# Gated cross-attention block: x loaded a second time with features on partitions, its layernorm statistics spread through DRAM

**Profile.** The page is one execution under the profiler, slowest core; times in us unless marked ns, Lnnn a source line. Parts: engine busy times, 40 slices in busy tenths (PEclk is TensorE's granted clock), DMA queues, the critical chain, the costliest instruction groups (busy, mean ns, idle before and its releaser), DMA issues.

```text
span 381.3 us, 6234 instructions; the slowest of 8 cores (376.8 to 381.3 us)
## 1 busy us (share of the span) xinstructions
PE 370.5 (97%) x1974; PEld 316.6 (83%) x1974; DVE 278.6 (73%) x688; ACT 235.1 (62%) x563; POOL 155.0 (41%) x217
## 2 busy tenths in 40 slices
PE   6899999999999999999999999999999999999996
PEld 4577888998899897888889988888888888888885
DVE  4587868876987787547377779797877987589514
ACT  4444458887888867645568888987656343733410
POOL 1341324364446543422206543955555556160000
PEclk9899999999999999999999999999999999999999
DMA  7954544446545664343314556495167111002003
GB/s 176 329 134 112 132 87 109 98 113 168 164 108 148 174 157 123 83 110 84 83 31 110 164 140 161 96 247 162 28 176 231 37 29 28 2 0 83 29 0 111
DMA packets 29424, 43.40 MB, mean 114 GB/s; under 512 B 4176, under 2 KB 10576, under 8 KB 29392
## 3 DMA queue, kind: packets, MB, share of 16 engines
q1 hardware_dynamic: 29392, 43.01, 42.2%
HBM read 20.98 MB, written 5.24 MB: 69 GB/s over the span
## 4 chain that ended last, share of the span: by engine, by line
PE 77%; DVE 9%; DMA 5%; ACT 4%; issue 2%; SPq 1%; POOL 1%; DVEq 0%; POOLq 0%; ACTq 0%
PE job L585 16%; PE job L674 10%; PE score L682 9%; PE job L599 8%; PE out L682 8%; PE tr L631 7%; PE out L654 7%; PE score L617 4%; PE score L620 4%; DMA first_stage<-wv 2%; PE out L599 2%; DVE probs L970 2%; DVE pT L983 2%; DMA ring<-wq 2%; ACT probs L815 2%
## 5 line engine op out<-in xcount | busy, mean ns | idle before, releaser
L1184 POOL TENSOR_SCALAR probs<-probs,inv_sums 128x256 f32<-128x256 f32 (+1 forms) x128 | 67.8, 543 | 122.8 <-DVE inv_sums L977 122.8
L815 ACT ACTIVATE probs<-probs,neg_max 128x256 f32<-128x256 f32 (+1 forms) x128 | 70.7, 557 | 14.9 <-DVE neg_max L970 14.7
L970 DVE CUSTOM_DVE_ANT_0 probs<-score,band 128x256 f32<-128x256 f32 (+1 forms) x128 | 57.0, 482 | 2.8 <-PE score L620 2.0
L983 DVE TENSOR_TENSOR pT<-tr,pT 128x512 fp32r<-128x512 f32 (+1 forms) x96 | 53.1, 594 | 6.9 <-ACT pT L827 5.6
L585 PE MATMUL job<-ctxT,wqk 128*128 128x512 f32 x192 | 54.2, 419 | 1.8 <-ACT ctxT L801 1.3
L827 ACT ACTIVATE pT<-tr 128x512 fp32r<-128x512 f32 (+1 forms) x96 | 45.3, 520 | 14.7 <-PE tr L631 14.5
L585 PE MATMUL job<-xT,wqk 128*128 128x512 f32 x180 | 47.2, 399 | 0.0
L631 PE MATMUL tr<-ident,probs 128*128 128x128 f32 x320 | 43.6, 273 | 0.3 <-POOL probs L1184 0.3
L585 PEld LDWEIGHTS job<-ctxT,wqk 128*128 128x128 f32 x192 | 35.0, 196 | 9.4 <-ACT ctxT L801 1.9
L654 PE MATMUL out<-pT,v 128*128 128x256 f32 (+3 forms) x256 | 42.3, 308 | 0.0
L631 PEld LDWEIGHTS tr<-ident,probs 128*128 128x128 f32 x320 | 36.7, 140 | 3.7 <-DVE pT L983 1.0
(11 more groups left out here) (136 smaller groups left out, 624.0 us busy)
## 6 DMA issues: line engine op xcount, KB each, us to landing
k_twice<-k_hi SPq DMA_DIRECT2D x64, 128.0 KB, 3.2
q_stack<-q_parts SPq DMA_DIRECT2D x64, 128.0 KB, 2.3
heads<-out_sb SPq DMA_DIRECT2D x12, 256.0 KB, 4.1
heads_raw<-heads SPq DMA_DIRECT2D x8, 384.0 KB, 5.0
ring<-wk SPq DMA_DIRECT2D x9, 256.0 KB, 4.5
ring<-wq SPq DMA_DIRECT2D x9, 256.0 KB, 3.2
x<-x SPq DMA_DIRECT2D x8, 256.0 KB, 8.6
ring<-wo SPq DMA_DIRECT2D x8, 256.0 KB, 3.5
```

The lines of the kernel that those rows point to most:

```text
L815: act.activation(probs[:, h, score_span(i)], probs[:, h, score_span(i)], ACT.Exp, bias=neg_max[:, c:c + 1], scale=-1.0, accum_out=sums[:, ...
L970: nc.vector.tensor_tensor_reduce(out=probs[:, h, score_span(i)], in0=score_ps[h][:, 0:n], in1=band[:, at_key:at_key + n], scale=-(HEAD ** ...
L983: dve.tensor_tensor(pT[:, h, LO, first:first + n, :], tr_ps[h][:, 0:n * P].rearrange("p (n m) -> p n m", m=P), pT[:, h, HI, first:first + ...
L1184: pool.tensor_scalar(probs[:, h, score_span(i)], probs[:, h, score_span(i)], inv_sums[:, c:c + 1], 1.0, ALU.mult, ALU.mult).then_inc(norme ...
```

**Old kernel.**

| what | value |
|---|---|
| profiled execution, slowest core (6) | span 381.3 us; cores 376.8 to 381.3 |
| time | 382.06 us |
| PE busy | 370.5 us (97%) |
| DVE busy | 278.6 us (73%) |
| ACT busy | 235.1 us (62%) |
| POOL busy | 155.0 us (41%) |
| PE busy in 0:5, 5:10, 10:15 us | 2.60, 3.71, 3.40 of 5.00 each |
| PE busy in 15:20, 20:25, 25:30, 30:35, 35:40 us | 5.00, 4.76, 4.52, 5.00, 4.92 |
| ACT, high part of a 128x512 chunk (L801) | 0.63 us |
| POOL, low part of a 128x512 chunk (L1159) | 1.29 us |
| DVE, low part of the fourth ctx chunk (L934) | starts at 9.86 us, takes 0.69 us |

**Computes.**

```
x1  = x  + tanh(g_attn) * attention(layernorm(x), ctx)      # 16 heads of 64, window of +-128 keys, exact softmax
out = x1 + tanh(g_mix)  * channel_mix(layernorm(x1))        # RWKV channel mix: shift, sigmoid gate, relu^2
# x, ctx: (16, 512, 512) float32; Wq, Wk, Wv: 512 x 1024; Wo: 1024 x 512; W_r, W_k, W_v: 512 x 512
# layernorm(x) = (x - mean(x)) / sqrt(var(x) + 1e-5), over the last axis
q, k, v = layernorm(x) @ Wq, ctx @ Wk, ctx @ Wv
```

**Change tried.** x is also handed over transposed (x_t, made by the host) and loaded with features on partitions, into the room of the low part of xT. The statistics of all four tiles of a batch element are taken in one unit. GpSimd makes the four roots in one instruction. The 128 x 8 means and roots are stored to DRAM and read back as one row copied to all 128 partitions (512 KB in SBUF). VectorE then subtracts the means in one instruction over 128 x 2048 and multiplies by the roots in four of 128 x 512; ScalarE rounds each to the high part and GpSimd subtracts for the low part. The 32 transposes and their eight PSUM banks' worth of splits are gone. The order of the opening and of the loads is another.

```diff
 def startup():
...
-    out += [job("k", 0), ("stats", 0, 0), job("v", 0, 0, 0), ("stats", 0, 1), ("apply", 0, 0), split("q", 0),
-            job("v", 0, 0, 1), ("apply", 0, 1), ("stats", 0, 2), ("stats", 0, 3), split("k", 1),
-            job("x", 0, 0), job("v", 0, 0, 2), ("apply", 0, 2), ("apply", 0, 3), split("ctx", 1, 0), job("x", 0, 1),
-            job("v", 0, 0, 3), job("x", 0, 2), job("x", 0, 3), split("ctx", 1, 1), job("k", 1),
-            split("ctx", 1, 2), job("q", 0), split("ctx", 1, 3), ("stats", 1, 0), split("q", 1), ("stats", 1, 1),
-            job("v", 1, 0, 0), ("apply", 1, 0), ("stats", 1, 2), job("v", 1, 0, 1), ("apply", 1, 1), ("stats", 1, 3),
-            job("q", 1), ("apply", 1, 2)]
-    out += [("scores", 0, 0), job("x", 1, 0), ("apply", 1, 3), job("x", 1, 1), job("v", 1, 0, 2), ("scores", 0, 1),
-            job("x", 1, 2), job("x", 1, 3), job("v", 1, 0, 3), ("scores", 0, 2)]
+    out += [("stats", 0), job("k", 0), job("v", 0, 0, 0), split("q", 0), split("k", 1), ("stats", 1), job("v", 0, 0, 1),
+            split("ctx", 1, 0), job("v", 0, 0, 2), split("ctx", 1, 1), ("centre", 0), ("apply", 0, 0), ("apply", 0, 1),
+            job("v", 0, 0, 3), ("apply", 0, 2), ("apply", 0, 3), split("ctx", 1, 2), split("ctx", 1, 3), job("k", 1),
+            ("centre", 1), ("apply", 1, 0), job("v", 1, 0, 0), ("apply", 1, 1), ("apply", 1, 2), split("q", 1),
+            job("v", 1, 0, 1), ("apply", 1, 3), job("q", 0), job("v", 1, 0, 2)]
+    out += [("scores", 0, 0), job("q", 1), ("scores", 0, 1), job("v", 1, 0, 3), ("scores", 0, 2)]
     return out
...
+            def load_xt(b):
+                for d in range(DT):
+                    sp.dma_start(xt_raw[b][:, d, :], x_t[b, d]).then_inc(xt_loaded[b], 16)
+
+            def store_rows(b):
+                sp.wait_ge(rstd_ready, b + 1)
+                sp.dma_start(ln_rows[b], x_mean_rstd[b][:, :, :].rearrange("p t a -> p (t a)")).then_inc(rows_stored, 16)
+
+            def load_rows(b):
+                sp.wait_ge(rows_stored, 16 * (b + 1))
+                sp.dma_start(rows[b][:, :], ln_rows[b:b + 1].rearrange("b p a -> b (p a)").to_broadcast([P, P * TILES * 2])).then_inc(rows_loaded, 16)
...
             load_x(0)
-            for c in range(9, FIRST_STAGE + RING):
+            load_x(1)
+            for c in range(9, 11):
                 load_chunk(c)
-            load_x(1)
+            load_xt(0)
+            for c in range(11, FIRST_STAGE + RING):
+                load_chunk(c)
             double_k(0)
             for n in "kr":
                 sp.dma_start(mu[n][:, :], mu_of[n]).then_inc(small_loaded, 16)
             for i, g in enumerate((g_attn, g_mix)):
                 sp.dma_start(tanh_g[:, i:i + 1], g.rearrange("(a n) -> a n", a=1).to_broadcast([P, 1])).then_inc(small_loaded, 16)
-            for c in range(FIRST_STAGE + RING, IN_START):
+            store_rows(0)
+            load_chunk(FIRST_STAGE + RING)
+            load_rows(0)
+            load_chunk(FIRST_STAGE + RING + 1)
+            load_xt(1)
+            store_rows(1)
+            for c in range(FIRST_STAGE + RING + 2, IN_START):
                 load_chunk(c)
+            load_rows(1)
             stack_q(0)
...
                     if name == "q":
-                        pe.wait_ge(job_done, job_value(("x", b, TILES - 1)))
+                        pe.wait_ge(x_done, DT * (b + 1))
...
+            def x_hi_part(b, d):
+                act.wait_ge(x_scaled, DT * b + d + 1)
+                act.activation(xT[b][:, HI, d, :], xt_raw[b][:, d, :], ACT.Copy).then_inc(x_hi, 1)
...
+            def row_of(b, a):
+
+                return rows[b][:, :].rearrange("q (p t a) -> q a t p", t=TILES, a=2)[:, a:a + 1, :, :]
+
+            def centre(b):
+                dve.wait_ge(xt_loaded[b], 16 * DT)
+                dve.wait_ge(rows_loaded, 16 * (b + 1))
+                xt = xt_raw[b][:, :, :].rearrange("q d (t p) -> q d t p", p=P)
+                dve.tensor_tensor(xt, xt, row_of(b, 0).to_broadcast([P, DT, TILES, P]), ALU.subtract).then_inc(x_centred, 1)
+
+            def ln_apply(b, d):
+                dve.wait_ge(x_centred, b + 1)
+                xt = xt_raw[b][:, d:d + 1, :].rearrange("q d (t p) -> q d t p", p=P)
+                dve.tensor_tensor(xt, xt, row_of(b, 1), ALU.mult).then_inc(x_scaled, 1)
...
+            def x_lo_part(b, d):
+                pool.wait_ge(x_hi, DT * b + d + 1)
+                pool.tensor_tensor(out=xT[b][:, LO, d, :], in0=xt_raw[b][:, d, :], in1=xT[b][:, HI, d, :].bitcast(F32),
+                                   op=ALU.subtract).then_inc(x_done, 1)
```

More of the change, by code:

```diff
@@ L228, in last_step_with, with program @@
     return max(s for s in range(len(STEPS)) if weights_for(chunk[0], s) == chunk)
-def program(nc, x, ctx_t, g_attn, g_mix, wq, wk, wv, wo, mix_w, mu_of, out):
+def program(nc, x, x_t, ctx_t, g_attn, g_mix, wq, wk, wv, wo, mix_w, mu_of, out):
+    ln_rows = nc.dram_tensor("ln_rows", (BATCHES, P, TILES * 2), F32, kind="Internal").ap()
     heads = nc.dram_tensor("heads", (BATCHES, TILES, P, PAIRS - KEPT, P), F32, kind="Internal").ap()
@@ L281, in program @@
         neg_max, sums, inv_sums = (small(n, [P, 2 * TILES]) for n in ("neg_max", "sums", "inv_sums"))
-        minus_half = small("minus_half", [P, 1])
+        minus_half = small("minus_half", [P, TILES])
         stats, mean_var = small("stats", [P, TILES, 6]), small("mean_var", [P, TILES, 2])
         var_eps, rstd = small("var_eps", [P, TILES]), small("rstd", [P, TILES])
+        x_mean_rstd = [small(f"x_mean_rstd{b}", [P, TILES, 2]) for b in range(BATCHES)]
         mu = {n: small(f"mu_{n}", [P, DT]) for n in "kr"}
@@ L295, in program @@
         second_x = at("second_x", 144 * KB, [P, TILES, D])
-        first_xn = at("first_xn", 164 * KB, [P, TILES, D])
-        second_xn = [at(f"second_xn{i}", o, [P, D]) for i, o in enumerate((174 * KB, OUT_SB, OUT_SB + N * 4))]
+        xt_raw = [at(f"xt_raw{b}", (40 + 16 * b) * KB, [P, DT, N]) for b in range(BATCHES)]
+        rows = [at("first_rows", 164 * KB, [P, P * TILES * 2]), at("second_rows", OUT_SB, [P, P * TILES * 2])]
         wo_p = [at("wo_first_parts", 80 * KB, [P, 2, PAIRS // 2, D], F32R),
@@ L330, in program @@
         small_loaded, small_done, tanh_done = sem("small_loaded"), sem("small_done"), sem("tanh_done")
-        ln_step, rstd_ready, x_normed = sem("ln_step"), sem("rstd_ready"), sem("x_normed")
+        ln_step, rstd_ready = sem("ln_step"), sem("rstd_ready")
+        rows_stored, rows_loaded, xt_loaded = sem("rows_stored"), sem("rows_loaded"), [sem(f"xt_loaded{b}") for b in range(BATCHES)]
+        x_centred, x_scaled, x_hi, x_done = sem("x_centred"), sem("x_scaled"), sem("x_hi"), sem("x_done")
         q_stacked, k_doubled = sem("q_stacked"), sem("k_doubled")
@@ L387, in job_parts @@
         def job_parts(what):
[L389 to L392, removed]
             if what[0] == "v":
@@ L407, in v_bank @@
             return mix_ps[t] if part == 0 else tr_ps[0]
-        def xn_tile(b, t):
-            return first_xn[:, t, :] if b == 0 else second_xn[t % 3][:, :]
         def heads_of(s):
@@ L554, in bank_free @@
                     pe.wait_ge(job_done, before[-1] + 1)
[L556 to L562, removed]
             def project_qk(what, half):
@@ L733, in _ @@
                     which, half = what
-                    if which[0] == "x":
-                        turn_x(which)
-                    elif which[0] == "v":
+                    if which[0] == "v":
                         project_v(which)
@@ L823, in turned_hi @@
                     act.wait_ge(split_by_pool, len([c for c in CHUNKS[:FIRST_STAGE] if c in BY_POOL]))
-                    act.wait_ge(x_normed, BATCHES * TILES)
+                    act.wait_ge(rstd_ready, BATCHES)
                 for h in range(2):
@@ L880, in _ @@
                     job_hi_part(what[0])
+                elif kind == "apply":
+                    x_hi_part(*what)
                 elif kind == "turn":
@@ L945, in job_lo_part @@
                     dve.tensor_tensor(dst[LO], bank, dst[HI].bitcast(F32), ALU.subtract).then_inc(job_done, 1)
[L947 to L961, removed]
+            def ln_stats(b):
+                n = (2 * TILES + 1) * b
+                for t in range(TILES):
+                    dve.wait_ge(x_loaded[b][t], 16)
+                    dve.bn_stats(stats[:, t, :], x_tile(b, t)).then_inc(ln_step, 1)
+                wait_alone(dve, ln_step, n + TILES, dve_passed)
+                for t in range(TILES):
+                    dve.bn_aggr(x_mean_rstd[b][:, t, :], stats[:, t, :]).then_inc(ln_step, 1)
+                dve.wait_ge(ln_step, n + 2 * TILES)
+                if b > 0:
+                    dve.wait_ge(rstd_ready, b)
+                dve.tensor_scalar(var_eps[:, :], x_mean_rstd[b][:, :, 1], EPS, None, ALU.add).then_inc(ln_step, 1)
@@ L963, in mask @@
             def mask(s, i):
+                if (s, i) == (0, 0):
+                    dve.wait_ge(x_scaled, DT)
```

(21 more changed lines are left out.)

**Outcome.** The kernel now needs 7.6% more time.

The kernel takes 410.8 us (median of 5 runs, 410.01 to 411.19) where the kernel before, beside it on the same chip, takes 381.3: a ratio of 1.076 (95% interval 1.0745 to 1.0776). It is slower by about 29.5 us. The profiled execution spans 409.0 us on its slowest core, and the eight cores lie between 407.0 and 409.0; against the 381.3 us of before that is 27.7 us.

What follows compares the result with a forecast made beforehand. TensorE was taken to bound the kernel from about 15 us on. First scores at 49.2 us instead of 43.2, less 1.7 us of transposes behind them, gave +4.3 us: 386.4 us, range 381 to 391.

Steps and rivals of the forecast that it cites:

- the first wait: TensorE before v 1,0, after k 1 ends at 29.2 us: waits 7 us for the ctx 1,2 and 1,3 splits.
- The second wait: TensorE between q 0 and its first scores: 2 us more to wait for q_stack, scores starting near 49.2 us.
- The rows would be there at 29 us: Opening's transfer queue: through at 22.7 us, then store (over 2.3 us), one chunk and broadcast; rows at about 29 us.
- the prediction's way to the other side: Opening: store and broadcast land early, rows arrive during v 0,3, only q_stack's wait stays: 380 us; chance of faster 0.17.
- From the rows to the last high part of x, 5 us: VectorE after the rows: subtraction four times 0.6 us, four multiplications 0.7 us each; last high part near 34 us.
- The ctx splits stand behind x, so v waits: ScalarE's order: splits of ctx 1,2 and 1,3 behind x end near 36 us; v 1,0 waits 7 us.
- 2 us more for q_stack: Before first scores: high and low parts, issues and landing (0.6 + 0.7 + 1.2 + 2.3 us) leave 2 us to wait.
- Nothing for the clock: Whole forecast: no term for a slower granted clock behind TensorE's waits.
- 4.3 us saved on TensorE: TensorE's path: 32 transposes removed, 3.5 us, and about 0.8 us of small gaps, 4.3 us in all.

**Why the prediction was wrong.**

The prediction was 386.4 us, in a range of 381 to 391, and slower; it came out slower, at 410.8. The direction was right, and so was the first wait: TensorE stands idle in v of the second batch element, for ctx splits that stand behind the preparation of x in the engines' order. The chain in front of it was reckoned far too short. The second wait, before the first scores, was foreseen, but not what makes most of it, and the slow clock behind both waits had no term.

The main cause of the 29.5 us is that x is no longer prepared beside TensorE's work but in one serial chain in the in-order engines: statistics, store, broadcast, five VectorE passes, ScalarE, GpSimd, for one batch element and then for the other, with work that TensorE needs standing behind it. Left out in steps, it shows its parts. Without the engines' work on x the kernel took 393.1 us, so that work costs 17.7 us, of which the second element's is 5.8 (the kernel took 405.0 us with that alone left out). Without the transfers too it took 381.25 us, so x_t, the stores and broadcasts and the waits for them in the load queue cost 11.8 us. Nothing of the loss is left then. These shares hold for taking them away in this order, and to about 1 us; the trip alone taken away gave 4.6 us (406.2), since the work behind it stayed. Within the 11.8 us the wait in the load queue is the smaller part: it held the load of the last ctx chunk up by 2.6 us, and the rest is that loads landed late among the added transfers (ctx of the second batch element in 10.1 us at the median, against 7.1 without them) and the slow clock behind the wait. How this rest divides between x_t and the broadcasts stays open.

- **The rows would be there at 29 us.** They were there at 37.4. The step gave the store and the broadcast little more than 2.3 us each, the median landing of q_stack's transfers in the kernel before, though they run among the loads. The store took 9.4 us and the broadcast 6.9, with the DMA engines 99% to 101% busy from 15 to 25 us. Issued on ScalarE's queue the store still took 7.1 us and the broadcast 7.6, and the kernel 408.0: the landing depends on what is in flight, not only on the queue. The trip was 10.0 us too short in the sum and began 1.6 us earlier than forecast (the store was issued at 21.1 us, not 22.7), so this is 8.4 us of the miss. Early rows alone would not have brought the time to the 380 us of the prediction's way to the other side: with a row that nobody stored, there at 27.8 us, the kernel still took 406.2 us.
- **From the rows to the last high part of x, 5 us.** It took 10.9 us, from 37.4 to 48.3. VectorE needed 3.84 us for the subtraction and mostly 1.07 for a multiplication (1.50 for one beside a GpSimd pass), against 2.4 and 0.7 reckoned from passes over neighbouring words; read as neighbours they took 2.29 and 0.69, and the kernel 406.0 us, 4.8 less. These are 3.2 us of it, and 1.8 us are the v job's two parts, which stand between the second and the third multiplication in the order of ScalarE and VectorE. The sum also dropped ScalarE's last rounding, 0.6 us: 29 + 2.4 + 2.8 + 0.6 is 34.8 and not 34. This is 5.9 us of the miss.
- **The ctx splits stand behind x, so v waits.** Right: the wait was there, 19.7 us at its longest piece instead of 7 in all. But the order was not the cause by itself. With these splits moved ahead of x the kernel took 409.7 us, because a wait of 13.4 us for x itself then stood in front of q 0.
- **2 us more for q_stack.** The wait was 8.8 us. The step counted q 0's own rounding and transfers, and left out that ScalarE rounds q 0 only behind the last high part of the second element's x: q 0 ended at about 59.2 us and was rounded at 65.9. With the second element's x left out the wait was 2.11 us, which is the size predicted for the rest. With that work moved later instead, the kernel took 415.2 us: q 2, the first job that reads it, then waited 7.2 us and ran at the slow clock (5.3 us instead of 2.9). This is 6.8 us of the miss.
- **Nothing for the clock.** The granted clock was 0.50 in both gaps, TensorE's lower level, and the first work behind each ran slowly: 18 matmuls took 5.72 us where at 2.74 us for twelve they take 4.1, and by the chain that ended last q 1 took 3.87 us instead of 2.74, and the four score matmuls in front of it 0.7 us more than at the full clock. This is 3.4 us.
- **4.3 us saved on TensorE.** The transposes are gone, but the new order takes most of it back. With no preparation of x and none of its transfers the kernel took 381.25 us against 382.2: on its slowest core a wait of 2.13 us before the first scores and a job of 4.50 instead of 2.88 us behind it are 3.7 us. The wait is the 2 us that the prediction reckoned for q_stack.

The sum closes on the profiles. The first scores were forecast at 49.2 us and came at 70.7, 21.5 us later: 8.4 for the transfers, 5.9 from the rows to the last high part, about 0.2 in the splits behind them, 6.8 for the rounding of q 0 and 1.6 for the clock make 22.9, and 1.4 us come off since six of v's matmuls were done ahead of the wait. Slow matmuls from the first scores on add 1.8 us, and the 1.7 us of transposes that stood behind the scores come off as forecast: 27.6 us, where the spans differ by 27.7.

**What to carry to other kernels.**

Before work is moved off the bounding engine, write down the new chain from its first input to the first instruction of that engine that needs it, with every in-order queue it goes through and what stands behind it there; the chain's length sets the price, and reordering alone, here twice, only chose which instruction paid. A trip through DRAM in the opening is priced by transfers of the same stretch and not by quiet ones, and whatever is behind its wait in the load queue is late with it. When a chain has several links, taking one away shows only that link: here removals in steps, down to none of the work, gave the shares, in the order in which they were taken away.

**What the runs showed of the hardware.**

- One float32 word in every 32 bytes as the second operand makes a VectorE pass over SBUF longer: 3.84 us against 2.29 for 128x2048 and 1.07 against 0.69 for 128x512.
- A GpSimd subtraction of 128x512 that takes 1.29 us elsewhere took 4.90 us beside VectorE's strided subtraction over 128x2048, which had begun 0.1 us earlier and took 3.87 us. The Trainium skill, "SBUF — State Buffer", section "SBUF: two separate sides", has the two engines share a port pair that one of them holds for a whole instruction while the other waits, where VectorE's has two operands in SBUF and GpSimd's reads SBUF; both hold for these two, and the row agrees: its last 1.1 us, behind the end of VectorE's, are about the 1.29 us that it takes alone.
- A transfer of 4 KB took 9.4 us to land while loads were in flight (DMA share 0.99 to 1.01), and 7.1 us on another engine's queue.
- With x's work and transfers all left out, TensorE stood idle for 2.1 us on every core, did four short score matmuls and then a job of twelve. The job took 4.50 us on four cores and 3.98 on one (on the slowest core the granted clock from 45 to 50 us was 0.75), and 2.9 us on the other three, which kept 1.00 from 40 to 50 us. So a gap of this length cost 1.1 to 1.6 us on some cores and nothing on others.
